# Cross-attention and expert layer, f16 pairs: the down projection with both weight parts in one 256-column matmul

## The edit

Per 128 rows of h, the high part was multiplied by the high and by the low part of the down weights in two matmuls of 128 columns that added into the same 128 PSUM columns. Now one matmul of 256 columns reads both parts and writes 256 PSUM columns. The bias and the matmuls with the low part of h still go to the first 128. VectorE brings the halves together in two additions: `finish_half` adds the residual to the second half in a ring buffer, `finish` adds the first half to that. `finish_half(b - 1)` stands ahead of `hidden_low(b)`, and `finish(b - 1)` behind it, where before `finish(b - 2)` stood. The bias matmul moves from the head of `down` to behind the matmuls with h's high part.

```diff
+        yt = stageT[:, NB * D:(NB + RING) * D].rearrange("p (r d) -> p r d", d=D)
...
-        psY = [psS[i][:, CH:CH + D] for i in range(RING)]
+        psY = [psS[i][:, CH:CH + 2 * D] for i in range(RING)]
...
+            def finish_half(b):
+
+                dve.wait_ge(y_in_psum, b + 1)
+                nc.vector.tensor_tensor(yt[:, b % RING, :], psY[b % RING][:, D:2 * D], rows[:, b, D:2 * D],
+                                        ALU.add).then_inc(y_part, 1)
+
             def finish(b):
 
                 dve.wait_ge(y_in_psum, b + 1)
-                nc.vector.tensor_tensor(yf[:, b, :], psY[b % RING], rows[:, b, D:2 * D], ALU.add).then_inc(y_ready, 1)
+                dve.wait_ge(y_part, b + 1)
+                nc.vector.tensor_tensor(yf[:, b, :], psY[b % RING][:, 0:D], yt[:, b % RING, :],
+                                        ALU.add).then_inc(y_ready, 1)
...
+                if b >= 1:
+                    finish_half(b - 1)
                 hidden_low(b)
-                if b >= 2:
-                    finish(b - 2)
-            finish(NB - 2)
+                if b >= 1:
+                    finish(b - 1)
+            finish_half(NB - 1)
             finish(NB - 1)
...
-                nc.tensor.matmul(psY[i], pick[:, bass.ds(e, 1), :].rearrange("p o w -> p (o w)"),
-                                 b12[:, F:F + D], start=True, stop=False, skip_group_check=True)
                 pe.wait_ge(h_high, b + 1)
                 for f in range(FC):
-                    for a in range(2):
-                        nc.tensor.matmul(psY[i], hp[:, i, 0, f * P:(f + 1) * P], w2p[:, a, bass.ds(e * F + f * P, P)],
-                                         start=False, stop=False, skip_group_check=True)
+                    nc.tensor.matmul(psY[i].rearrange("p (a d) -> p a d", a=2), hp[:, i, 0, f * P:(f + 1) * P],
+                                     w2p[:, :, bass.ds(e * F + f * P, P)],
+                                     start=(f == 0), stop=False, skip_group_check=True)
+                nc.tensor.matmul(psY[i][:, 0:D], pick[:, bass.ds(e, 1), :].rearrange("p o w -> p (o w)"),
+                                 b12[:, F:F + D], start=False, stop=False, skip_group_check=True)
                 pe.wait_ge(h_low, b + 1)
                 for f in range(FC):
-                    last = nc.tensor.matmul(psY[i], hp[:, i, 1, f * P:(f + 1) * P],
+                    last = nc.tensor.matmul(psY[i][:, 0:D], hp[:, i, 1, f * P:(f + 1) * P],
                                             w2p[:, 0, bass.ds(e * F + f * P, P)],
```

More of the change, by code:

```diff
@@ L267, in build @@
         y_in_psum = sem("y_in_psum")
+        y_part = sem("y_part")
         y_ready = sem("y_ready")
```

## What the kernel has to compute

```python
x = x + xattn(layernorm(x), ctx)           # 1024 x 128
c = layernorm(x)
expert_id = argmax(c @ wr + br, axis=-1)   # 8 experts
h = gelu(einsum('bsh,ehf->ebsf', c, w1) + b1)   # F = 512, exact gelu
y = einsum('ebsf,efh->ebsh', h, w2) + b2
out = x + (y of expert_id)                 # 1024 x 128, fp32
```

## Baseline

| | |
|---|---|
| median of 3 runs | 265.16 us (263.92 to 265.46) |
| the profiled execution's own time | 264.06 us |
| its span in the trace | 262.2 us |
| PE / DVE / ACT / POOL busy over the span | 198.8 / 175.6 / 153.0 / 136.8 us |
| first expert matmul to last down matmul | 218.9 to 255.7 us |
| stretch 227.1 to 252.3 us: busy PE / DVE / ACT / POOL | 25.10 / 11.11 / 12.40 / 11.28 us of 25.20 |
| granted TensorE clock, same stretch | 1.00 |

### Its profile

The page is one execution under the profiler, slowest core; times in us unless marked ns, Lnnn a source line. Parts: engine busy times, 40 slices in busy tenths (PEclk is TensorE's granted clock), DMA queues, the critical chain, the costliest instruction groups (busy, mean ns, idle before and its releaser), DMA issues.

```text
span 262.2 us, 5174 instructions
## 1 busy us (share of the span) xinstructions
PE 198.8 (76%) x1721; PEld 145.0 (55%) x1721; DVE 175.6 (67%) x363; ACT 153.0 (58%) x233; POOL 136.8 (52%) x185
## 2 busy tenths in 40 slices
PE   0349699379969999999999998699841007999990
PEld 0113266236746766667666666599741006988880
DVE  2997887348979979799799796977745001545340
ACT  2289398167849788698686995892020002845430
POOL 2359999892960923907509259960001720244433
PEclk9997997869999999999999999799955555999997
DMA  6995199099998999999999989799000237000000
GB/s 230 401 347 155 40 242 266 22 226 199 248 214 207 246 221 257 242 249 253 240 256 254 257 201 257 107 228 192 0 0 0 100 125 238 4 32 17 17 23 0
DMA packets 127135, 44.68 MB, mean 170 GB/s; under 512 B 107734, under 2 KB 124910, under 8 KB 127118
## 3 DMA queue, kind: packets, MB, share of 16 engines
q1 hardware_dynamic: 126104, 42.87, 69.3%
q0 software_dynamic: 864, 1.58, 1.8%
q10 hardware_dynamic: 150, 0.00, 0.0%
HBM read 14.15 MB, written 4.01 MB: 69 GB/s over the span
## 4 chain that ended last, share of the span: by engine, by line
PE 41%; POOL 16%; issue 13%; DVE 12%; ACT 8%; DMA 7%; ACTq 0%; DVEq 0%; POOLq 0%
POOL qn L408 8%; ACT Pf L566 6%; PE psS L1116 5%; PE psO L927 5%; PE psX L927 4%; DVE S L701 3%; PE psS L912 3%; DMA PT<-Phl 3%; PE psS L914 3%; PE psS L913 3%; POOL rows_by_expert L505 3%; PE psO L930 2%; PE psS L1098 2%; PE psX L930 2%; PE psS L1101 2%
## 5 line engine op out<-in xcount | busy, mean ns | idle before, releaser
L701 DVE TENSOR_SCALAR_CACHE_REDUCE S<-psS 128x1024 f32<-128x1024 f32 (+1 forms) x56 | 61.8, 1105 | 22.5 <-ACT Pf L566 15.5
L566 ACT ACTIVATE Pf<-S,negb 128x1024 f32<-128x1024 f32 (+1 forms) x56 | 59.1, 1056 | 26.5 <-DVE negb L710 21.1
L719 DVE TENSOR_TENSOR Phl<-Pf,Phl 128x1024 f16<-128x1024 f32 x41 | 55.6, 1356 | 2.4 <-ACT Phl L582 2.4
L912 PE MATMUL psS<-qTh,gh 128*128 128x512 f16 (+1 forms) x104 | 40.3, 388 | 19.5 <-issue 6.3
L582 ACT CAST Phl<-Pf 128x1024 f16<-128x1024 f32 x48 | 50.2, 1045 | 7.7 <-DMA PT<-Phl 5.9
L445 POOL TENSOR_TENSOR Phl<-Pf,Phl 128x256 f16<-128x256 f32 x28 | 17.9, 671 | 48.0 <-ACT Phl L582 47.7
L913 PE MATMUL psS<-qTl,gh 128*128 128x512 f16 (+1 forms) x104 | 40.4, 388 | 0.0
L914 PE MATMUL psS<-qTh,gl 128*128 128x512 f16 (+1 forms) x104 | 40.4, 388 | 0.0
L927 PE MATMUL psO<-qn,PT 128*128 128x256 f16 x204 | 39.1, 284 | 0.0
L930 PE MATMUL psO<-qn,PT 128*128 128x128 f16 x204 | 37.3, 226 | 0.0
L927 PE MATMUL psX<-qn,PT 128*128 128x256 f16 x204 | 36.2, 273 | 0.0
(11 more groups left out here) (179 smaller groups left out, 373.6 us busy)
## 6 DMA issues: line engine op xcount, KB each, us to landing
stageT<-in_w SPq DMA_DIRECT2D x8, 512.0 KB, 4.3
stageT<-in_ctxT SPq DMA_DIRECT2D x6, 512.0 KB, 6.7
PT<-in_ctx SPq DMA_DIRECT2D x6, 512.0 KB, 6.8
rows_by_expert<-stageT SPq DMA_DIRECT2D x5, 385.5 KB, 3.5
S<-rows_by_expert SPq DMA_DIRECT2D x3, 514.0 KB, 6.0
PT<-Phl SPq DMA_TRANSPOSE x48, 4.0
Pf<-in_x SPq DMA_DIRECT2D x1, 512.0 KB, 4.0
stageT<-in_x SPq DMA_DIRECT2D x1, 512.0 KB, 4.4
```

Of the source, the lines that this page charges most:

```text
L566: nc.scalar.activation(Pf[:, e % 3, 0:b - a], S[:, a:b], ACT.Exp, bias=negb[:, bass.ds(t, 1)], accum_out=Lp[:, bass.ds(t * NG + e, 1)]).th ...
L701: nc.vector.tensor_scalar(out=S[:, a:b], in0=psS[n % 3][:, 0:b - a], scalar1=1.0 / GS, scalar2=None, op0=ALU.mult, op1=ALU.max, accum_out= ...
L719: nc.vector.tensor_tensor(lo, Pf[:, e % 3, 0:hi.shape[1]], hi, ALU.subtract).then_inc(low_done, 1)
L912: nc.tensor.matmul(dst, g_h, qTh[:, a:b], start=True, stop=False)
```

## Measured

New time over old: 0.9843, so faster.

The changed kernel takes 260.69 us (median of 4 runs, 260.33 to 262.04), the kernel before 265.31 us beside it (263.92 to 266.05): ratio 0.9843, 95% interval 0.9805 to 0.9882, so 3.1 to 5.2 us less. The profiled execution took 260.76 us with a span of 258.9 us, 3.3 us shorter than before. Some executions, of whatever kernel, are a per cent or more slower without a difference in it: a median with its range is over all executions, a ratio over the others alone.

The account below looks back on a forecast made before the run. The prediction took TensorE's issue of matmuls with new register addresses to bound the expert blocks: 5.1 us saved in blocks 2 to 12, less 0.6 us at the end, is 4.5 off 265.2, so 260.7 us, range 258.5 to 263.5.

Parts of the forecast that it names:

- What bounds the blocks: Expert blocks, TensorE: a matmul's 0.115 us is the price of issuing it with a new register address, not of its columns.
- The price of one address: High-part matmuls of down: 0.115 us each with a new address, against 0.056 us queued in block 0.
- The columns: Four 256-column matmuls in down: columns at twice 0.056 us just fit 0.115 us, so 0.46 us instead of 0.92.
- the term of the sum that was mis-sized: Blocks 2 to 12: 11 x 0.46 = 5.1 us off the path; blocks 0 and 1 gain nothing.
- The end: Blocks 13 and 14: each down takes about 1.4 us instead of 1.06, partly hidden by queued scatters; 0.6 us given back.
- the wait for hidden_low: hidden_low(b) waits for down(b - 1): done in time in the loop, but not in blocks 13 and 14, without an up between.
- VectorE and GpSimd in the loop: Per block, VectorE's 1.25 us (0.28 us more per block) and GpSimd's 0.98 + 0.30 us per scatter stay below the 1.9 us period.
- The way to a slower kernel: 0.115 us belongs to h's tiles or traffic and doubles, VectorE stalls blocks: 266.9 us; slower by over 1% got 0.05.

## Looking back

### Why the prediction was right

The kernel got 4.6 us faster in its median (265.31 to 260.69 us, 3.1 to 5.2 us by the interval) where 4.5 us were forecast. The main cause is the forecast one: the old loop was bound by the register operations that compute an expert's weight addresses, and the wide matmul of the down projection needs four of them fewer per block. Giving the changed kernel four address computations back cost it 0.44 us per block, and the whole gain. What the forecast missed is a wait instruction that the new order adds to a block, some 0.1 us; and part of the agreement to 0.1 us is luck.

Below, up(b) and down(b) are the first and second projection of block b, and times per block are from down(3) to down(5).

- **What bounds the blocks.** The prediction read 0.115 us per matmul in the running loop, against 0.056 us in block 0 where instructions were queued and in the four matmuls that use old addresses, as the price of a new register address. Shown. With constant addresses and nothing else changed, the eight matmuls of a block take 0.45 us instead of 0.92, and a block 1.62 us instead of 2.34. The Trainium skill, "TensorE: Matmul & The Clock Gate", section "Wait — 56ns, not 53.3ns?", gives 55.6 ns from start to start for 128 columns at 2.4 GHz; the 0.45 us for eight agree.
- **That it is the addresses, not the matmuls.** Giving the changed kernel four address computations more per block, with its number and width of matmuls kept, made it 265.99 us, 1.0097 times the kernel before the change. Its block then had as many register operations as the old one and four matmuls fewer, and took 2.43 us against 2.34. In the other direction, when both orders had constant addresses, twelve blocks took the same: 20.51 us in the changed order, 20.48 in the old one without two stops of 2.74 us in all. This is the strongest evidence: the gain per block disappears with the addresses.
- **The price of one address.** The prediction counted 0.115 us for a matmul together with its address. As part of the block the address alone is 0.11 us: (2.43 - 1.99) / 4 with four added to the changed kernel, (2.34 - 1.90) / 4 with four narrow matmuls and their addresses taken out of the old one, so that the matmul adds next to nothing. Part of the price shows only ahead of the next up, whose first instructions come late. The sum was not touched by this, since it took the old group's 0.115 us whole.
- **The columns.** The four wide matmuls were to run at 0.115 us each, their 256 columns hidden behind the address work. They do: in the loop they start 0.112 us apart, and their weight loads take 0.43 us, as those of four narrow ones do. In block 0 they take 0.44 us, where eight narrow ones took 0.45, and nothing is gained, as forecast.
- **A wait put at nothing: the term of the sum that was mis-sized.** 5.1 us were forecast for blocks 2 to 12, 0.46 in each. A block gained 0.35 us (2.34 - 1.99), and from down(0) to the end of down(12) the change gained 4.3 us: 3.87 to the start of down(12), and 0.41 in that down (1.29 to 0.88 us). The prediction had no term for the bias matmul's move. With the bias behind the wide matmuls, the waits for `y_ready` and `h_high` stand together, and from block 3 on TensorE's queue has an instruction more that only waits for a semaphore (12 records, none there before). In the changed kernel's trace the next register operation starts 0.106 us after it. With the rule "0.112 us for a register operation, 0.106 for this one, nothing for a matmul", worked out from these records, the estimate for the change is 4 x 0.112 - 0.106 = 0.34 us per block, and 0.35 was measured; for four narrow matmuls and their addresses less it is 0.45, and 0.44 was measured. Ten blocks up to down(12) have the instruction, about 1 us, of the size of the missing 0.8. No run has it removed, so its share is read from the records and not shown by experiment.
- **The end, right in size, wrong in what it means.** From the end of down(12) to the end of the last scatter pass 5.75 us instead of 5.16, the forecast 0.6 us, and the trace shows the wait for hidden_low: from down(13) to down(14) pass 1.38 us, for the 1.4 forecast. But with one addition and VectorE's old order the end was not shorter (6.78 us against 6.63, from the start of down(12)): there three additions queue behind the gelu and the low part of block 14. So the new additions cost the end nothing that the old order would have saved.
- **VectorE and GpSimd in the loop.** They were to stay off the path. For VectorE this is shown: with the second addition removed the block stayed at 2.00 us. GpSimd's scatters, 0.98 + 0.30 us, fit a 2 us block.
- **How much of the hit is owed to the argument.** By the traces the change is worth 3.7 us (4.3 - 0.6), within the interval. The forecast of 4.5 us had 0.8 us too much in the loop. That the medians differ by 4.6 us is in part luck: in the profiled pair the parts that the change does not touch took 0.4 us more after it (the clock's rise 0.64 us for the change, the work before the expert blocks 1.04 us against it), so they do not explain it; and the kernel before, timed again beside the other kernels, took 263.94 and 264.23 us, 3.3 and 3.5 us above 260.69.
- **The way to a slower kernel.** It wanted the 0.115 us to be a matter of h's tiles or of traffic, and to double with the width. Eight matmuls on the same tiles at 0.45 us with constant addresses exclude it.

### To carry to other kernels

Where matmuls read tiles at run-time addresses, compare the pace of the same line just after a wait with its pace in the running loop: 0.056 against 0.115 us here said that TensorE was short of instructions, although its records showed it busy all the time. Then count the address computations rather than the matmuls, and let one address serve more work: a wider matmul, or a second use of the same address in the block, which costs no register operation. Count the waits as well: two waits ahead of one matmul came out here as an instruction of its own. A bias matmul left between them, as in the kernel before, might save some 0.1 us per block; no run tried it. Weigh such a change over the whole loop, since an address computation saved or added in one group also moves the start of the next one.

### What was not expected of the hardware

- A register operation costs TensorE about 0.11 us in a loop that is bound by them, and a matmul with its weight load next to nothing there: 9 operations in the down with 25 matmuls (four of them wide) and the added wait took 2.43 us, 9 with 29 narrow ones 2.34 us. Where they do not bind, they are free: with constant down addresses 10 of them per block, 9 of these in the up, fit into 1.62 us, the time of 29 matmuls.
- At the full pace of 0.056 us per matmul TensorE stopped twice, in up(9) and from down(10) into up(13), for 1.2 to 1.6 us in all each time, in both profiled executions of the old order with constant addresses, with no engine or transfer named as the releaser ("issue"). No slower kernel of this study, and not the changed order at the same pace with 25 matmuls per block, showed them. That they came again in the same blocks speaks for the instruction stream and not for chance; the cause was not isolated and stays open. The Trainium skill, "Runtime: NRT & Kernel Launch", section "Instruction fetch mechanics", says that instructions are fetched ahead in blocks and that this is mostly hidden; no run here shows whether the stops are such a fetch.
- The granted clock of TensorE rose from 1.2 to 2.4 GHz 5.3 us after up(0)'s first matmul in the profile before, and 4.0 us in the one after, the matmuls ahead of the rise being the same ones (0.11 us each in both). Together with the rest ahead of down(0), which is the same but for one bias matmul, it makes executions differ: from up(0) to down(0) the eight profiles took 4.84 to 5.67 us, and up(0) itself started between 217.98 and 221.57 us. So the interval of the measured ratio is 2 us wide, while the time per block in one trace shows a difference of 0.1 us.
